# dt times x of four late units: from GpSimd to VectorE, behind the eleventh scan

### What does this kernel compute?

```python
x = silu(dwconv_causal(x, conv_w, conv_b))        # 128 channels
dt = softplus(x_dbl[..., :R] @ dt_w.T + dt_b)
def step(h, inp):                                 # h: 128 channels x 16 states
    u_t, dt_t, B_t, C_t = inp                     # u is x
    dA = exp(dt_t[..., None] * A)
    h = h * dA + (dt_t * u_t)[..., None] * B_t[:, None, :]
    y = einsum('bdn,bn->bd', h, C_t)
    return h, y
y = scan(step) + u * Dp
out = (y * silu(z)) @ out_w.T
```

### Which lines change?

For units 12 to 15 the product dt times x is made by VectorE instead of GpSimd. VectorE does it in units 10 to 13, behind its eleventh scan (p = 10); it waits for the same three things. Nothing else is changed.

```diff
+    DU_DVE = (12, 13, 14, 15)
...
 # GpSimd, at the end of its unit u
-                if 0 < u < UNITS - 2:
+                if 0 < u < UNITS - 2 and u + 2 not in DU_DVE:
                     dt_times_x(u + 2)
...
 # VectorE
+            def dt_times_x(u):
+                dve.wait_ge(sem("dt_ready"), u + 1)
+                dve.wait_ge(sem("du_in_dram"), 16 * u)
+                dve.wait_ge(sem("x_ready"), u + 1)
+                dve.tensor_tensor(du[:], dt[:], x_of(u), ALU.mult).then_inc(sem("du_ready"), 1)
...
 # VectorE, between(u, p)
+                if p == 10:
+                    if u + 2 in DU_DVE:
+                        dt_times_x(u + 2)
```

### What does the profiler show before the change?

The page is one execution under the profiler, slowest core; times in us unless marked ns, Lnnn a source line. Parts: engine busy times, 40 slices in busy tenths (PEclk is TensorE's granted clock), DMA queues, the critical chain, the costliest instruction groups (busy, mean ns, idle before and its releaser), DMA issues.

```text
span 552.9 us, 5695 instructions
## 1 busy us (share of the span) xinstructions
PE 463.2 (84%) x1653; PEld 180.2 (33%) x1653; DVE 481.8 (87%) x591; ACT 376.7 (68%) x666; POOL 474.9 (86%) x157
## 2 busy tenths in 40 slices
PE   2977968878799797979898889888988987795987
PEld 1422322323233332324233424342334332332343
DVE  2675985989898998999989989999999999999951
ACT  2488685686867786777858497869785885364643
POOL 5552799998989999899999998999999999999800
PEclk9999989999989897989799799999998997796999
DMA  4149795958392936648384839293949395830000
GB/s 58 16 61 213 157 200 124 209 143 178 95 206 70 199 97 155 155 113 181 100 168 138 182 114 195 85 207 103 198 112 202 98 196 123 188 60 9 0 11 19
DMA packets 51008, 71.05 MB, mean 129 GB/s; under 512 B 16498, under 2 KB 17442, under 8 KB 50978
## 3 DMA queue, kind: packets, MB, share of 16 engines
q1 hardware_dynamic: 47986, 69.36, 55.3%
q0 software_dynamic: 1024, 1.05, 2.7%
q10 hardware_dynamic: 1968, 0.29, 0.3%
HBM read 60.19 MB, written 10.49 MB: 128 GB/s over the span
## 4 chain that ended last, share of the span: by engine, by line
DVE 38%; PE 37%; issue 10%; ACT 7%; POOL 3%; DMA 2%; SPq 2%; DVEq 0%; ACTq 0%
DVE st L1529 21%; DVE st L1514 8%; PE ps L630 5%; PE ps L729 3%; PE ps L717 3%; PE ps L692 3%; PE ps L811 2%; POOL st L491 2%; PE ps L657 2%; PE ps L700 2%; PE ps L705 2%; ACT ps L1094 2%; PE ps L669 1%; PE ps L745 1%; DVE zr L1535 1%
## 5 line engine op out<-in xcount | busy, mean ns | idle before, releaser
L491 POOL TENSOR_TENSOR st<-st,repC 128x2048 f32<-128x2048 f32 x63 | 285.2, 4529 | 20.0 <-ACT carry L1100 14.4
L1529 DVE TENSOR_TENSOR_SCAN st<-ps,carry,st 128x512 f32<-128x512 f32 x192 | 235.1, 1267 | 4.7 <-ACT ps L1094 3.8
L1094 ACT ACTIVATE ps<-dtS,negA 128x512 f32<-128x512 f32 x256 | 170.8, 681 | 48.3 <-DVE st L1529 47.3
L482 POOL TENSOR_TENSOR st<-duS,repB 128x2048 f32<-128x2048 f32 x30 | 135.9, 4530 | 0.5 <-DMA duS<-du_dram 0.5
L1529 DVE TENSOR_TENSOR_SCAN st<-ps,zero,st 128x512 f32<-128x512 f32 x64 | 78.8, 1269 | 5.3 <-ACT ps L1094 4.9
L717 PE MATMUL ps<-st,fold 128*32 128x512 f32 x504 | 69.6, 625 | 12.8 <-POOL st L491 12.8
L1514 DVE TENSOR_TENSOR st<-duS,ps 128x2048 f32<-128x2048 f32 x33 | 74.9, 2270 | 0.2 <-issue 0.2
L630 PE MATMUL ps<-act,wT 128*128 128x512 f32 x128 | 57.8, 593 | 0.3 <-ACT act L1037 0.3
L463 POOL DMA_INDIRECT x<-in_L_tok_ple_table,idx x32 | 31.0, 968 | 29.4 <-DMA dtS<-dt_dram 13.0
L692 PE MATMUL ps<-xr,Bw 128*128 128x512 f32 x68 | 38.2, 645 | 7.9 <-ACT bc_sb L1086 6.2
L669 PE MATMUL ps<-xr,wT 128*32 128x512 f32 x32 | 20.4, 725 | 22.3 <-DVE st L1514 22.3
(11 more groups left out here) (141 smaller groups left out, 634.0 us busy)
## 6 DMA issues: line engine op xcount, KB each, us to landing
repC<-bc_dram SPq DMA_DIRECT2D x64, 256.0 KB, 10.4
duS<-du_dram SPq DMA_DIRECT2D x60, 256.0 KB, 4.4
dtS<-dt_dram SPq DMA_DIRECT2D x60, 256.0 KB, 7.4
repB<-bc_dram SPq DMA_DIRECT2D x60, 128.0 KB, 3.0
dt_dram<-dt SPq DMA_DIRECT2D x16, 256.0 KB, 3.2
du_dram<-du SPq DMA_DIRECT2D x16, 256.0 KB, 2.0
bc_dram<-bc_sb SPq DMA_DIRECT2D x16, 64.0 KB, 11.1
dtS<-dt_dram SPq DMA_DIRECT2D x8, 128.0 KB, 3.0
```

The source lines that it names most:

```text
L482: pool.tensor_tensor(st[:, r], duS[:, u % 2], row, ALU.mult).then_inc(sem("dbu_pool"), 1)
L491: pool.tensor_tensor(st[:, r], st[:, r], row, ALU.mult).then_inc(sem("hc_ready"), 1)
L1094: sc.activation(decay_bank(u, r, q), dtS[:, u % 2, q], ACT.Exp, scale=negA[:, way(u), q, r:r + 1]).then_inc(sem("decay_ready"), 1)
L1529: dve.tensor_tensor_scan(st[:, r, q, order], decay_bank(u, r, q)[:, order], st[:, r, q, order], first, ALU.mult, ALU.add).then_inc(sem("sc ...
```

### How fast was the old version?

| what | us |
|---|---|
| time, median of 3 runs | 557.37 |
| the profiled execution's own time | 554.74 |
| its span | 552.9 |
| busy: VectorE / GpSimd | 481.8 (87%) / 474.9 (86%) |
| busy: TensorE / ScalarE | 463.2 (84%) / 376.7 (68%) |
| VectorE's scans, 256 of 128 x 512 | 235.1 + 78.8 |
| GpSimd's products with C, 63 of 128 x 2048 | 285.2 |
| GpSimd's products with B, 30 of 128 x 2048 | 135.9 |
| GpSimd's dt times x, 15 of 128 x 512 | 19.2 |

### Did it help?

New time over old: 1.0172, so slower.

| | before | after |
|---|---|---|
| median | 555.85 us (4 runs) | 562.91 us (4 runs) |
| ratio, 95% interval | | 1.0172 [1.0125, 1.0219] |
| profiled execution / its span | 554.74 / 552.9 us | 563.69 / 561.9 us |
| VectorE busy | 481.8 us | 494.5 us |
| GpSimd busy | 474.9 us | 470.5 us |

The ratio and its interval are taken from the fast runs alone; the plain quotient of the two medians is 1.0127.

A forecast was written before the change was run, and what follows sets the result against it. VectorE alone was taken to pace the last units: 2.4 us of added products less 1.5 us of recovered waits gave 0.9 us more, 557.4 + 0.9 = 558.3 us, with a range of 554.5 to 561.5 us.

The forecast's parts named there:

- VectorE alone paces these units: Last units: VectorE alone sets the pace, so taking four products of 1.28 us, 5.1 us in all, from GpSimd shortens nothing.
- The 28 us that were read for the unit from 496 us on: Unit from 496 us: still about 28 us, though GpSimd is busy for only 24.93 us and VectorE for 27.61 us.
- 0.6 us each, 2.4 us in all: Middle and late units: four products of 0.69 us added to VectorE, counted at 0.6 us each for overlap, 2.4 us.
- About 1.5 us of VectorE's waits: Same stretch: of VectorE's 2.3 us of waits for ScalarE's decay and TensorE, about 1.5 us recovered through earlier GpSimd products.
- The slower end that was named, 562.2 us: No waits recovered, and delayed eleventh scans hold up the carry and GpSimd's product, another 2.4 us: 562.2 us.

### Why was the prediction wrong?

The main cause: VectorE's dt times x reads both inputs from SBUF, and such a product did not run while GpSimd's SBUF products did. In GpSimd's unbroken row it took 5.78, 1.90, 4.91 and 0.71 us, 13.3 us instead of the 2.4 counted, on an engine that was busy for 27 to 28 of every 28 us. With one input taken from a PSUM bank instead, everything else in place, the four took 0.67 us each and the kernel was 0.54% slower than before instead of 1.72%. Put alone into the kernel before, as an extra product into a scratch tile, the same form cost 2.09%, and with one input in PSUM 0.35%. By these two pairs the waits are worth 1.2% to 1.7% of the kernel. And with only units 13 to 15 moved, one product with both inputs in SBUF met a moment in which GpSimd itself waited: it took 0.67 us.

- The prediction held that taking the four products from GpSimd shortens nothing, as VectorE alone paces these units. No gain was seen: with GpSimd relieved and VectorE only signalling (a product of 128x1 in place of 128x512), the kernel was 0.71% slower than before. But the pace is not VectorE's work alone: in that run VectorE was busy on its path from unit 10 to its last product for 166.5 us, before 165.9 us, and idle for 9.9 us of it instead of 4.8. On it VectorE waited 4.3 us for ScalarE's decay and 3.7 us for TensorE's results, against 1.4 and 0.9 us before. (The 28 us that were read for the unit from 496 us on are the length of the window chosen; from VectorE's first product with B in unit 14, at 468.83 us, to that in unit 15, at 498.75, it is 29.9 us.)
- The step that failed is the price of the four products on VectorE, "0.6 us each, 2.4 us in all": they took 13.3 us. The 692 ns behind it were read from a product at 37.6 us, when GpSimd was issuing gathers and multiplying nothing. VectorE's other late products and scans read PSUM (y times z with its PSUM input takes 0.68 us beside GpSimd's products), so they gave no warning either. One row of the kernel before did: its last product with C, both inputs in SBUF, started at 526.16 us and ended at 526.96, 0.55 us after GpSimd's last product (526.41):

```profile
526.16 0.80 DVE L1701 TENSOR_TENSOR st<-st,repC 128x512 f32<-128x512 f32 x1
...
522.68 3.73 POOL L536 TENSOR_TENSOR st<-st,repC 128x512 f32<-128x512 f32 x3
```

- The Trainium skill, page "SBUF — State Buffer", section "Who interferes with whom", states this: a VectorE instruction with two SBUF inputs contends with a GpSimd instruction that reads SBUF, and one with at most one SBUF input, outside VectorE's 2-port modes, does not. The traces agree: 5.78 us at most against 0.67. By the Trainium skill, the same page, section "SBUF: two separate sides", the one that starts first holds the shared ports for its whole instruction and the other is blocked; here VectorE also stood past the end of the GpSimd instruction that it had met: 6.62 us across the ends of four pieces, where GpSimd's products had been cut into quarters.
- About 1.5 us of VectorE's waits were counted as recovered. In the changed kernel the wait of 1.4 us for the decay was in fact gone, and VectorE was idle for 3.4 us of its path instead of 4.8; but there the long products held VectorE back by 10.5 us, which can have given the others that time. With the PSUM operand, where nothing held it back, it was idle for 5.2 us: the lighter GpSimd alone recovered nothing, and the path was 2.5 us longer than before.
- The slower end that was named, 562.2 us, is near the measured 562.91 us by luck. It was to come from late carries holding GpSimd up, behind scans delayed by 0.6 us each. GpSimd's waits for carries did grow, from 0.9 to 15.2 us, but behind VectorE's stalls; with the PSUM operand, where the scan is delayed by 0.6 us alone, they came to 6.4 us and the loss was 0.54%.

What stays open: a loss of 0.5 to 0.7% that is also there when VectorE only signals. In its profile 2.8 us lie behind the last unit, where TensorE was granted 0.53 of its clock in one stretch of 5 us, and VectorE waits longer on its path. Open too is why the kernel with only units 13 to 15 moved was slower (2.72%) than the one with all four, though its products took 8.6 us instead of 13.3: in its profile, too, VectorE waits longer on its path and the clock is low near the end.

### What carries over to other kernels?

Before work is moved from GpSimd to VectorE, look at where the inputs lie: with both in SBUF the product is worth its own duration only while GpSimd is not multiplying, and else it waits for a gap in GpSimd's row. Take a duration from a row where the neighbour engine does what it will do in the new place, and give the instruction one PSUM input where that can be had. When a busy time grows for no reason, compare the ends of its instructions with the ends of another engine's: a fixed distance (0.55 us here) points at the one that holds it, and a probe with other inputs can show it.

### What was not expected of the hardware?

VectorE does not always get in at the end of the GpSimd instruction that runs. In four kernels the first such product stood past at least one end: 5.78 us in the changed kernel, 6.62 us with GpSimd's products cut into quarters, 7.20 us with only units 13 to 15 moved, and 5.75 us for the extra product in the kernel before. In all four it came in only when GpSimd had run out of work: GpSimd's next instruction began 1.8 to 2.1 us after the end of its last, released by a carry or a scan that comes behind VectorE's product. So each engine waited for the other. Later products often came in at the next end (0.71 to 1.90 us); what decides it is not known. When VectorE comes in between two, GpSimd's next 128x2048 product takes 4.97 to 5.00 us instead of 4.52. And a kernel with less work on GpSimd and almost the same on VectorE was slower by 0.7%, with TensorE's clock granted at 1.00 before and 0.53 there, between 5 and 10 us behind GpSimd's last product, although TensorE had been busy for the same 3.22 us of the 5 us ahead.
